# Graph attention on one core: TensorE's 48 steps written out in place of a loop of 24 iterations over two steps

## The chip, the cores and the metric

The kernel runs on one core of a Trainium2 chip. The metric is device time in microseconds (us) of one execution, lower is better. Three runs of the kernel before gave 2946.25, 2947.62 and 2951.64 us; their median is 2947.62 us. The profile is of one further execution, which took 2936.34 us, with a span of 2934.8 us.

## What is computed

One graph-attention layer with eight heads over 6144 nodes, with a layer norm before it and a residual after it, all in float32 at the edges:

```python
h0 = max(layernorm(x), 0)                      # x: 6144 x 512
h  = einsum('ni,hif->hnf', h0, W)              # 8 heads, 64 features each
s1, s2 = einsum(h, a1), einsum(h, a2)          # per head and node
scores = leaky_relu(s1[:, :, None] + s2[:, None, :], 0.2)
scores = where(adj > 0, scores, -9e15)         # adj: 6144 x 6144 int32
out = einsum('hnm,hmf->hnf', softmax(scores), h)
return x + elu(out, heads side by side)        # 6144 x 512
```

Almost all the work is the last einsum with its masked weights: for each head a 6144 x 6144 matrix of weights times a 6144 x 64 matrix.

## The kernel before, in words

**Stages.** Three short stages come first: the norm, h and the scores; exponentials per node; and the scaled right-hand sides, which are written to the scratch tensor `parts_dram`. The main stage begins at some 436 us of the span and fills the rest. Since exp(leaky_relu(a + b)) is one product of per-node factors where a + b is positive and another where it is negative, the main stage needs only two matrices of zeros and powers of two as weights, `b8` and `c8`, made from a comparison and the mask by bit operations.

**Steps.** The main stage is NS = 48 steps. A step is one head for one block of 8 tiles of 128 nodes (6 blocks x 8 heads). A step runs over 24 pairs of source tiles (`k`); for each pair TensorE does 32 matmuls (2 tiles x 8 destination tiles x 2 kinds of weight), 128 x 128 weights by 130 columns, all at line 1011. They add up in the 8 banks of PSUM, one per destination tile. With 8 opening matmuls (line 1033, they set the banks) a step has 776 matmuls. The first two pairs are done together, bank by bank, and so are the last two. The pairs come in three groups of 8 (`G` = 3, `UG` = 8).

**Who feeds whom.** ScalarE (line 824) and, for some pairs, VectorE (line 855) compare; there are 8 buffers for the results. VectorE makes `b8` (line 870) and `c8` (line 876) into 4 buffers each, so that it can be at most four pairs ahead of TensorE. At a step's end VectorE reads the banks (lines 895 and 902), and then spreads the finishing operations of that step over the next one (lines 914 to 942), with one exponential by ScalarE (line 831) between pairs 13 and 14. In steps 0 to 38 VectorE also turns six pieces of `adj` into a mask for a later block (line 183), the first two of them behind pair 7. SyncE's queue issues in a written order: a load of `adj`, which waits for such a mask piece, and then a load of four pairs of `parts` (line 602, two buffers), again and again; once a step also a row of s1 and a transpose of the mask (line 187). GpSimd loads and stores the residual's rows once per block, that is every eighth step.

**TensorE's program.** It is the function `step(s)`, called for `2 * i` and `2 * i + 1` in a loop over `i` (line 1057, 24 iterations). There `s` is a register value, so each wait compares a semaphore with a register that is worked out ahead of it (lines 1004, 1006, 1031), and behind the waits of each pair stands an increment of a semaphore that nobody waits for (`own`, recorded at line 164). The row of `fill_parts` for line 1033 is also addressed through a register. There is an inner loop over the middle group, `pe.Fori(1, G - 1)` (line 1042); with G = 3 it has one iteration. The other engines have loops of their own over the steps, which the change leaves alone.

Of the kernel before, what the change touches and what calls it, by code (L numbers as in the profile page):

```python
# [5 lines left out]
def gat_kernel(nc, x, adj, w, a1, a2, out):  # L6
# [6 lines left out]

    N, D = x.shape
    H, _, F = w.shape
    P = 128
    KC = D // P
    HF = H * F
    FE = F + 1
# [5 lines left out]
    NS = NB * H  # L25
    UG = 8
    G = NU // UG
# [22 lines left out]
    with ExitStack() as ctx:  # L50
# [72 lines left out]
        for _ in range(5):  # L123
# [30 lines left out]
        fill_parts = em[:, :, :].rearrange("p t h -> p (t h)").bitcast(bf16)[:, 0:H * FE].rearrange(  # L154
            "p (h f) -> p h f", f=FE)
# [6 lines left out]
        def own(engine, kind):  # L162

            engine.sem_inc(passed[kind], 1)
# [28 lines left out]
        with ExitStack() as c1:  # L193
# [47 lines left out]
            def _(sp):  # L241
# [15 lines left out]
                def loads(i, first):  # L257
                    for k in range(PI):
                        n = PI * i + k

                        sp.wait_ge(hnt_psum, 2 * n + 2)
                        if not first:
                            own(nc.sync, "sp")
                        sp.dma_start(xin[:, k % 2], x_tiles[bass.ds(n, 1)].rearrange("u j e d -> (u j) e d")).then_inc(
                            x_ready[k % 2], 16)
                        if first and k == 0:
                            for c in range(1, KC):
                                load_w(c)
                        elif k % (PI // 2) == 0:
                            move_tile(2 * i + 2 * k // PI - 1, not first)  # L270
                        for _, c, q in unit_chunks(i, k):

                            sp.wait_ge(mask1_ready, q + 1)
                            sp.dma_start(adj_in[:, c % 2], adj_tiles[bass.ds(i, 1), k // 3, :, c * AC:(c + 1) * AC]
                                         .rearrange("u j m -> (u j) m")).then_inc(adj1_ready[c % 2], 16)
# [5 lines left out]
                for c, (rows, ready, _, free, count) in enumerate(last_chunks):  # L281
                    sp.wait_ge(free, count)
                    sp.dma_start(rows, adj_tiles[BT // 2, BT % 2, :, c * AC:(c + 1) * AC]).then_inc(ready, 16)
                    if c == 1:
                        move_tile(BT - 1, False)
# [707 lines left out]
        @block.tensor  # L993
        def _(pe):
            nc.tensor.sem_inc(pair_done, PD0)
            pe.wait_ge(fill_ready, 3)

            def step(s):
                def wait_for(g, k):

                    now = UG * (G * s + g) + k
                    if k % CH == 0:
                        pe.wait_ge(parts_ready[k // CH], 16 * (G * s + g + 1))
                    pe.wait_ge(b_ready, now + 1)
                    if k % 2 == 0:
                        pe.wait_ge(c_ready, C0 + CS * s + (UG // 2) * g + k // 2 + 1)
                    own(nc.tensor, "pe")

                def products(k, e, t, stop):
                    for which, of in enumerate((b8, c8)):  # L1010
                        last = nc.tensor.matmul(  # L1011
                            bank[t][:, which * HALF:(which + 1) * HALF], of[:, k % RING, t * P:(t + 1) * P, e],
                            parts[:, k // CH, k % CH, e, which, :], start=False,
                            stop=stop and which == 1, skip_group_check=True)
                    return last

                def pairs(g, ks):
                    for k in ks:
                        wait_for(g, k)
                        for e in range(2):  # L1020
                            for t in range(BT):
                                last = products(k, e, t, False)
                        last.then_inc(pair_done, 1)


                for k in range(FIRST):
                    wait_for(0, k)
                for t in range(BT):

                    if t % 2 == 0:  # L1030
                        pe.wait_ge(acc_read, TP * s + t // 2 + 1)
                        own(nc.tensor, "pe")
                    nc.tensor.matmul(  # L1033
                        bank[t][:, HALF:2 * HALF].rearrange("p (l f) -> p l f", l=2), tiny[:],
                        fill_parts[:, bass.ds(s & (H - 1), 1), :].broadcast_to([P, 2, FE]), start=True, stop=False,
                        skip_group_check=True)
                    for k in range(FIRST):
                        for e in range(2):
                            last = products(k, e, t, False)
                last.then_inc(pair_done, FIRST)  # L1040
                pairs(0, range(FIRST, UG))
                with pe.Fori(1, G - 1) as g:
                    pairs(g, range(UG))
                pairs(G - 1, range(UG - LAST))

                for k in range(UG - LAST, UG):
                    wait_for(G - 1, k)
                for t in range(BT):
                    for k in range(UG - LAST, UG):
                        for e in range(2):  # L1050
                            last = products(k, e, t, k == UG - 1 and e == 1)
                    if t < BT - 1:
                        last.then_inc(banks_done, 1)
                    else:
                        last.then_inc(pair_done, LAST)

            with pe.Fori(0, NS // 2) as i:
                for odd in range(2):
                    step(2 * i + odd)

        @block.gpsimd
        def _(pool):
# [42 lines left out]
```

## Time and profile before

| | us |
|---|---|
| median of three runs | 2947.62 |
| profiled execution | 2936.34 |
| its span | 2934.8 |
| TensorE busy with matmuls in it | 2491.7 (85%) |
| VectorE busy | 2336.8 (80%) |
| ScalarE busy | 2232.4 (76%) |

Busy time is summed over all stages. Matmuls overlap in their pipeline, so each lasts some 220 ns, while in an unbroken run one starts every 58 ns. Instructions of the engines' sequencers (register work, waits, branches) are not counted as busy; they are found under the engine's name with a q, as PEldq for TensorE's.

### The profile page before, as it was taken

How to read it: one execution, taken by the hardware profiler on the slowest of the kernel's cores; microseconds unless marked ns; L12 is line 12 of the kernel's file. 1: busy time of each engine (PE TensorE's matmuls, PEld its weight loads, DVE VectorE, ACT ScalarE, POOL GpSimd, SP SyncE). 2: the span in 40 equal slices, each digit the busy share in tenths (PEclk: the TensorE clock that was granted, in tenths of full speed). 3: DMA queues.
4: the chain of work that ended last, by engine and by line, in shares of the span. 5: the costliest groups of instructions: out<-in, count | busy, mean ns of one | idle time of the engine just before them, and what ended most of it. 6: DMA issues, size and time to landing. Idle time of an engine off the chain costs nothing.

```text
span 2934.8 us, 100400 instructions
## 1 busy us (share of the span) xinstructions
PE 2491.7 (85%) x38226; PEld 2365.8 (81%) x38226; DVE 2336.8 (80%) x3347; ACT 2232.4 (76%) x2221; POOL 180.1 (6%) x144
## 2 busy tenths in 40 slices
PE   7995009989889888988988988988888898999997
PEld 4553009889889888988988988988888898999997
DVE  4444988889878878887988987988887898888887
ACT  3332349879878779788887986978887888898985
POOL 1222750000000000000000000000000000000000
PEclk9998559999999999999999999999999999999999
DMA  5654565455546545446555565554564555242222
GB/s 169 195 181 124 181 229 163 149 147 153 152 142 209 141 139 168 135 136 210 151 147 146 150 176 165 164 150 139 153 192 135 154 162 137 79 139 82 82 76 74
DMA packets 389992, 438.44 MB, mean 149 GB/s; under 512 B 164720, under 2 KB 337136, under 8 KB 389616
## 3 DMA queue, kind: packets, MB, share of 16 engines
q1 hardware_dynamic: 382704, 407.22, 47.4%
q0 software_dynamic: 6912, 25.17, 2.3%
q8 instruction: 362, 5.93, 0.9%
q14 instruction: 14, 0.11, 0.0%
HBM read 356.25 MB, written 38.34 MB: 134 GB/s over the span
## 4 chain that ended last, share of the span: by engine, by line
PE 51%; DVE 9%; issue 9%; ACT 7%; DMA 6%; DVEq 2%; SPq 1%; ACTq 0%; POOL 0%; POOLq 0%
PE psum L1011 50%; ACT arena L824 7%; DMA arena<-parts_dram 5%; DVE arena L870 2%; DVE arena L876 2%; DVE arena L855 2%; DMA arena<-mask 1%; DVE scratch L902 1%; DVE mask L183 1%; PE psum L1033 1%; DVEq L870 1%; DVE scratch L914 1%; DVE scratch L895 0%; SPq L785 0%; ACTq L824 0%
## 5 line engine op out<-in xcount | busy, mean ns | idle before, releaser
L1011 PE MATMUL psum<-arena 128*128 128x130 f16 x36864 | 2244.0, 223 | 111.6 <-DMA arena<-parts_dram 82.3
L1011 PEld LDWEIGHTS psum<-arena 128*128 128x128 fp8e5 x36864 | 2215.5, 99 | 123.3 <-issue 121.6
L824 ACT ACTIVATE arena<-arena,neg_s 128x1024 int8 (+1 forms) x1968 | 2057.9, 1138 | 192.2 <-DVE arena L876 178.8
L870 DVE SCALAR_TENSOR_TENSOR arena<-arena,pattern 128x512 int32<-128x512 int32 x1152 | 834.9, 747 | 386.1 <-PE psum L1011 356.6
L876 DVE SCALAR_TENSOR_TENSOR arena<-arena 128x1024 int32<-128x1024 int32 x576 | 701.5, 1218 | 0.0
L1033 PE MATMUL psum<-em,tiny 128*128 x384 | 94.5, 246 | 287.3 <-DVE arena L876 191.9
L1033 PEld LDWEIGHTS psum<-em,tiny 128*128 128x128 bf16 x384 | 42.8, 111 | 296.9 <-issue 296.9
L855 DVE TENSOR_SCALAR arena<-arena,neg_s 128x1024 uint8 (+1 forms) x336 | 251.9, 750 | 0.0
L468 PE MATMUL psum<-scratch 128*128 128x512 f32 x384 | 208.3, 634 | 0.0
L831 ACT ACTIVATE scratch<-scratch,zero_col 128x512 f32<-128x512 f32 x48 | 34.6, 722 | 224.6 <-DVE scratch L925 224.6
L183 DVE TENSOR_SCALAR mask<-adj_bytes 128x1024 uint8<-128x1024 int32 x285 | 189.3, 682 | 12.9 <-DMA arena<-mask 10.8
L1073 POOL DMA_DIRECT2D out<-scratch x24 | 12.7, 534 | 2415.6 <-DVE scratch L942 2415.5
L465 PEld LDWEIGHTS psum<-scratch 128*128 128x128 f32 x384 | 70.8, 190 | 83.4 <-issue 82.5
L411 ACT COPY arena<-psum 128x512 f32 (+1 forms) x48 | 27.6, 575 | 95.6 <-PE psum L468 95.6
L895 DVE TENSOR_TENSOR scratch<-psum,coef 128x260 f32<-128x260 f32 x192 | 77.2, 423 | 9.3 <-PE psum L1011 4.3
L696 ACT CAST scratch<-scratch 128x1040 f16<-128x1040 f32 x32 | 34.3, 1080 | 61.2 <-DMA parts_dram<-scratch 31.9
L902 DVE TENSOR_TENSOR scratch<-scratch,psum 128x260 f32<-128x260 f32 x192 | 75.7, 415 | 0.0
L368 DVE COPY scratch<-psum 128x32 f32 (+1 forms) x24 | 4.6, 191 | 84.8 <-PE psum L465 84.8
L306 POOL TENSOR_TENSOR scratch<-scratch,arena 128x512 f32<-128x512 f32 x48 | 56.8, 1184 | 202.3 <-ACT arena L411 202.3
L636 POOL TENSOR_TENSOR scratch<-arena,fm 128x1040 f32 (+1 forms) x24 | 64.1, 2687 | 40.9 <-DVE scratch L629 16.4
L629 DVE TENSOR_TENSOR scratch<-scratch 128x1040 f16<-128x1040 f32 x24 | 59.4, 2499 | 8.5 <-ACT scratch L696 8.5
L468 PEld LDWEIGHTS psum<-scratch 128*128 128x128 f32 x384 | 58.3, 192 | 0.0
(78 smaller groups left out, 577.4 us busy)
## 6 DMA issues: line engine op xcount, KB each, us to landing
arena<-parts_dram SPq DMA_DIRECT2D x288, 520.0 KB, 4.9
adj_bytes<-in_adj SPq DMA_DIRECT2D x285, 512.0 KB, 4.0
arena<-s1t_dram SPq DMA_DIRECT2D x48, 512.0 KB, 4.5
parts_dram<-scratch SPq DMA_DIRECT2D x16, 1040.0 KB, 5.0
scratch<-in_x SPq DMA_DIRECT2D x24, 512.0 KB, 5.4
scratch<-in_x POOLq DMA_DIRECT2D x24, 512.0 KB, 6.3
out<-scratch POOLq DMA_DIRECT2D x24, 512.0 KB, 8.0
parts_dram<-adj_bytes SPq DMA_DIRECT2D x8, 1040.0 KB, 4.8
```

Source lines behind the costliest of these rows:

```text
L183: return nc.vector.tensor_scalar(mask[:, bass.ts(chunk, AC)], rows, 0.0, float(TOP), ALU.is_gt, ALU.mult)
L465: last_s = nc.tensor.matmul(bank[4][:, e * 2 * H:(e + 1) * 2 * H], hn_t[:, k % 2, c, e, :], v_sb[:, c, :], start=(c == 0), stop=(c == KC - ...
L468: last = nc.tensor.matmul(bank[2 + e][:, :], hn_t[:, k % 2, c, e, :], w_sb[:, c, :], start=(c == 0), stop=(c == KC - 1))
L636: nc.gpsimd.tensor_tensor(f_scaled[:, k % 3], hx[:, bass.ds(2 * u, 2)], factor(fm, u), ALU.mult).then_inc(scaled_ready[1], 1)
L824: nc.scalar.activation(cmps[:, k % CRING, :, e], s1b[:, bass.ds(s & 1, 1), :].rearrange("p a n -> p (a n)"), ACT.Sign, bias=neg_s2[:, 2 * ...
L855: nc.vector.tensor_scalar(cmp8[:, k % CRING, :, 1], s1b[:, bass.ds(s & 1, 1), :].rearrange("p a n -> p (a n)"), neg_s2[:, 2 * k + 1:2 * k ...
L870: nc.vector.scalar_tensor_tensor(out=b32[:, k % RING, :], in0=cmp32[:, k % CRING, :], scalar=pattern32[:, bass.ds(k * H + (s & (H - 1)), 1 ...
L876: nc.vector.scalar_tensor_tensor(out=c32[:, k % RING:k % RING + 2, :].rearrange("p a n -> p (a n)"), in0=cmp32[:, k % CRING:k % CRING + 2, ...
L895: nc.vector.tensor_tensor(c_sums[:, 2 * i:2 * i + 2, :], halves(i, 1), coef[:, bass.ds(last & (H - 1), 1), bass.ds(BT * block_of(last) + 2 ...
L902: nc.vector.tensor_tensor(c_sums[:, 2 * i:2 * i + 2, :], c_sums[:, 2 * i:2 * i + 2, :], halves(i, 0), ALU.add).then_inc(acc_read, 1)
L1011: last = nc.tensor.matmul(bank[t][:, which * HALF:(which + 1) * HALF], of[:, k % RING, t * P:(t + 1) * P, e], parts[:, k // CH, k % CH, e, ...
L1033: nc.tensor.matmul(bank[t][:, HALF:2 * HALF].rearrange("p (l f) -> p l f", l=2), tiny[:], fill_parts[:, bass.ds(s & (H - 1), 1), :].broadc ...
```

## The change

TensorE's `step` is called 48 times with a plain number, so that the program holds all 48 steps one behind the other; the loop's branch goes, the waits compare with constants, the two `own` calls and the register address of `fill_parts` go, and the inner loop of one iteration is a Python loop. The matmuls, their order and what each waits for are the same. Nothing changes on the other engines.

```diff
@@ wait_for(g, k)
                     if k % 2 == 0:
                         pe.wait_ge(c_ready, C0 + CS * s + (UG // 2) * g + k // 2 + 1)
-                    own(nc.tensor, "pe")
@@ step(s)
                     if t % 2 == 0:
                         pe.wait_ge(acc_read, TP * s + t // 2 + 1)
-                        own(nc.tensor, "pe")
                     nc.tensor.matmul(
                         bank[t][:, HALF:2 * HALF].rearrange("p (l f) -> p l f", l=2), tiny[:],
-                        fill_parts[:, bass.ds(s & (H - 1), 1), :].broadcast_to([P, 2, FE]), start=True, stop=False,
+                        fill_parts[:, s & (H - 1), None, :].broadcast_to([P, 2, FE]), start=True, stop=False,
                         skip_group_check=True)
...
-                with pe.Fori(1, G - 1) as g:
+                for g in range(1, G - 1):
                     pairs(g, range(UG))
...
-            with pe.Fori(0, NS // 2) as i:
-                for odd in range(2):
-                    step(2 * i + odd)
+            for s in range(NS):
+                step(s)
```

## Rows read from the trace of the kernel before

**Rows 1.** Waits of TensorE over the span: us in total, times, longest.
```profile
PE psum L1033 <- DVE arena L876: 191.9, 6, 165.2
PE psum L1033 <- issue: 94.9, 18, 6.0
PE psum L1011 <- DMA arena<-parts_dram: 82.3, 32, 4.9
```
**Rows 2.** Branches of TensorE's two loops, outer, inner: ns min/median/max, first and last.
```profile
L1057 PEldq COMPARE_BRANCH  x24: 67/5346/5804, 532.5 to 2916.1; - x24
...
L1042 PEldq COMPARE_BRANCH  x48: 67/67/74, 468.1 to 2901.3; - x48
```
**Rows 3.** Windows from TensorE's last matmul before each taken branch to its next.
```profile
533.63:538.92 5.29, 0.00 (x0) 0.01 (x1) 4.30 (x8) 4.49 (x5) 0.00 (x0) 0.89 0.75 161
...
2821.51:2825.36 3.85, 0.00 (x1) 0.01 (x1) 3.68 (x8) 3.85 (x4) 0.00 (x0) 0.92 0.49 143
sum 121.47, PE 0.07 PEld 0.15 DVE 96.38 ACT 114.11 POOL 0.00; mean PE 0.00 PEld 0.01 DVE 4.19 ACT 4.96 POOL 0.00
```
**Rows 4.** TensorE in order of time, a step behind the branch (step 24).
```profile
1697.90 0.28 PE L1033 MATMUL psum<-em,tiny 128*128 x1 [5.72 <-issue]
1697.98 1.07 PE L1011 MATMUL psum<-arena 128*128 128x130 f16 x8
...
1717.66 31.37 PE L1011 MATMUL psum<-arena 128*128 128x130 f16 x512 [2.46 <-DMA arena<-parts_dram]
```
**Rows 5.** The same for a step with no branch before it (step 23).
```profile
1644.54 0.23 PE L1033 MATMUL psum<-em,tiny 128*128 x1
1644.61 0.63 PE L1011 MATMUL psum<-arena 128*128 128x130 f16 x8
...
1649.12 11.26 PE L1011 MATMUL psum<-arena 128*128 128x130 f16 x192 [0.20 <-DVE arena L876]
1662.40 29.78 PE L1011 MATMUL psum<-arena 128*128 128x130 f16 x512 [2.03 <-DMA arena<-parts_dram]
```
**Rows 6.** Windows, steps behind a branch: 2, 4, ... 36, each whole.
```profile
538.92:588.88 49.96, 47.92 (x777) 47.56 (x777) 39.67 (x56) 37.13 (x37) 0.00 (x0) 0.94 0.45 139
...
sum 906.24, PE 863.53 PEld 856.42 DVE 714.50 ACT 684.41 POOL 8.45; mean PE 47.97 PEld 47.58 DVE 39.69 ACT 38.02 POOL 0.47
```
**Rows 7.** Windows, the others: steps 3, 5, ... 37, without the branch that follows.
```profile
588.88:636.14 47.26, 45.39 (x777) 44.91 (x776) 43.99 (x64) 43.28 (x43) 0.00 (x0) 1.00 0.55 162
...
900.52:954.54 54.02, 47.43 (x776) 46.80 (x776) 44.10 (x64) 45.13 (x44) 2.12 (x4) 0.94 0.71 224
...
1644.54:1692.18 47.64, 45.40 (x776) 44.93 (x776) 43.98 (x64) 43.03 (x42) 0.00 (x0) 1.00 0.56 163
...
sum 892.84, PE 830.94 PEld 821.81 DVE 792.13 ACT 788.27 POOL 8.48; mean PE 46.16 PEld 45.66 DVE 44.01 ACT 43.79 POOL 0.47
```
**Rows 8.** Windows near the end, without masks: steps 40, 42, 44, 46; then step 43.
```profile
sum 185.99, PE 185.97 PEld 185.35 DVE 148.08 ACT 157.27 POOL 2.12; mean PE 46.49 PEld 46.34 DVE 37.02 ACT 39.32 POOL 0.53
...
2680.26:2725.74 45.48, 45.24 (x777) 44.91 (x776) 40.72 (x58) 43.39 (x43) 0.00 (x0) 1.00 0.29 85
```
**Rows 9.** All engines in order of time, middle of step 23's first group.
```profile
1655.49 1.25 DVE L183 TENSOR_SCALAR mask<-adj_bytes 128x1024 uint8<-128x1024 int32 x2
1656.41 0.34 SPq L785 DMA_DIRECT2D adj_bytes<-in_adj  x1
1657.19 0.40 SPq L602 DMA_DIRECT2D arena<-parts_dram  x1
1660.49 0.72 ACT L831 ACTIVATE scratch<-scratch,zero_col 128x512 f32<-128x512 f32 x1 [4.61 <-DVE scratch L925]
```
**Rows 10.** TensorE's sequencer instructions of `own`: ns min/median/max, first and last.
```profile
L164 PEldq EVENT_SEMAPHORE  x1344: 51/51/51, 435.2 to 2912.7; - x192
```
**Rows 11.** DMA queues: packets, MB, share; first of 1490 to 1594 us, then the page's whole span.
```profile
q8 instruction: 15, 0.25, 1.0%
...
q8 instruction: 362, 5.93, 0.9%
```

## The prediction

> **What bounds the kernel now.** I read the waits of TensorE first, then what its sequencer does at the places they name, then windows step by step. Of the waits only three kinds are long [rows 1]. The six for VectorE at line 1033 hold one of 165.2 us, which is the start of the main stage; the other five, 26.7 us, and the 18 put down to "issue", 94.9 us, are one thing: together 121.6 us in 23 places, all at the start of an even step, where the loop jumps back. The records of TensorE's sequencer show it: the branch of line 1057 takes 5.35 us in the median when it is taken and 67 ns in the one case when it isn't [rows 2]. The sequencer reaches the first one at 532.5 us while the matmuls go on until 533.6, so 1.1 us of it is covered and TensorE stands for the rest. From the last matmul before each taken branch to the next matmul the 23 windows sum to 121.47 us, 5.3 to 6.0 us each in the stretch with masks and 3.7 to 3.9 us behind it [rows 3].
>
> The second thing is the step behind the branch. It begins at half speed: eight matmuls start over 1.07 us where they take 0.63 in a step without a branch before it [rows 4, 5]; the granted clock is 0.94 over such a step and 1.00 over one without a branch before it [rows 6, 7], so the two rates are its levels of 1.2 and 2.4 GHz, and what came before the fall was the wait at the branch. Then comes a second wait, in both kinds of step, at the ninth pair: 2.46 and 2.03 us [rows 4, 5]. It hangs on a chain that starts with TensorE's first two pairs: VectorE goes on to pair 7, makes the first mask pieces (1655.5 us), SyncE's queue then issues a load of `adj` and behind it the load of `parts` (1657.2), and TensorE goes on at 1662.40 [rows 5, 9]. It is 17.9 us from the step's start to there in step 23 and 19.8 in step 24 [rows 4, 5]: the slow first pairs move the whole chain. Last, in some steps the clock falls again behind that second wait: 512 matmuls take 31.37 us in place of 29.78 [rows 4, 5]. I find this in 6 of the 18 even steps from 2 to 36 and in 2 of the odd ones outside the residual's transfers (below).
>
> **The change part by part.** *The 23 taken branches.* They go. TensorE's next work is then ready: steps 3, 5, ... follow their predecessors with no branch and start at once (step 23 with no wait before it [rows 5]), although VectorE reads the same banks at the same point. Removed: 121.5 us [rows 3]. One end of this term is that figure. The other would be that something else makes TensorE wait at these starts; the nearest rows say at most 0.2 us (the wait at the third pair [rows 5]), 5 us in all. I take 121.5.
>
> *The slow start of even steps.* Steps 2 to 36 take 906.24 us in 18 windows, 50.35 each [rows 6]. The 18 steps without a branch before them take 892.84 us, but four of these (9, 17, 25, 33; 53.8 to 54.9 us, one is shown) are slowed by GpSimd's transfers of the residual once a block, at DMA busy 0.7 in place of 0.56 [rows 7]. The other 14 have (892.84 - 4 x 54.2) / 14 = 48.3 us; the typical one, with no fall of the clock, 47.8 (47.26 and 47.64 are shown). An even step without its branch should be one of these: between 48.3, if the clock falls as often in it, and 47.8. I take the middle, 48.1: 18 x 2.25 = 40.5 us. Steps 40 to 46 take 46.5 each and their odd neighbours 45.48 [rows 8]: 4 x 1.0 = 4 us; step 38, which is half of the one kind and half of the other, 1 us. Sum 45.5 us. The four block steps keep their price, since the transfers are released by work of the step before and hit the same place.
>
> *The `own` increments, the register work and the inner loop.* 1344 increments of 51 ns are 68.5 us of the sequencer [rows 10], 48 inner branches of 67 ns 3.2 us [rows 2]. What hides them is the work queued before them: the sequencer is 1.1 us ahead of the matmuls when it reaches the branch, and runs of 512 matmuls with 16 such places in them hold 58.2 ns a matmul [rows 5]. Uncovered they can be only where the queue is empty, behind the two or three waits of a step: 0.1 us each would be some 10 us in all. Since the waits now stand at the matmuls or at some other instruction, the restart could as well be later by as much. Taken at 0, ends 10 us either way.
>
> *What gets late next.* The cover for everything else was never the branch: in odd steps VectorE is busy 43.98 us of 47.64 and ScalarE 43.0 [rows 7], and ScalarE has a pause of 4.61 us in each for its exponential [rows 9]. Both fit into 47.8, but with 4 us to spare, not more. The next limit is the chain to the ninth pair, which is in the 47.8 already.
>
> Sum: 121.5 + 45.5 = 167 us. The profiled execution, 2936.34 us (span 2934.8, so 1.5 outside it), would go to 2769. The median of the runs is 11 us above the profiled one; I take the same 167 off it, since the branches are as many: 2780.6, said as 2780.
>
> **The rivals.** *A: the waits move.* Back to back, steps leave VectorE, ScalarE and the queues no 5.7 us to recover: in the pauses VectorE did 4.19 us of work and ScalarE 4.96 [rows 3]. Or the second wait, then in every step with nothing to break the rhythm, brings the clock down each time. Either way the even steps keep their 50.35 us and only the pauses go: 2947.6 - 121.5 = 2826. If the clock fell in all 36 steps with masks, at 1.6 us each, it would be 2780 + 57 = 2837. For it: the narrow 4 us. Against it: both kinds of step begin their last 512 matmuls in the same state (VectorE four pairs ahead, the most its buffers allow), and the odd steps show what follows such a start without a pause.
>
> *B: slower, by the supply of the program.* A queue brings 15 blocks of program in the 104 us of two steps, 362 in all [rows 11]. If the straight program's blocks came late, each would stop TensorE as the branch does now. The place is every boundary between blocks, the price so much per block: 360 blocks at 0.46 us take the whole gain, at 1 us each the time is 2947.6 - 167 + 360 = 3140. For it: the branch shows that a missing block costs 5 us. Against it: 15 blocks in each pair of steps mean that the loop's body is fetched anew each time already, and inside it no wait points to it. The Trainium skill (Runtime: NRT & Kernel Launch, Instruction fetch mechanics) says that the next block is fetched while the present one runs and that this is mostly hidden; the trace agrees, with no stop inside the two steps.
>
> *C: no change.* The branch itself is cheap, and its 5.35 us are a wait that TensorE has anyway, so that it only changes its name: 23 x 0.07 us (the inner branch, [rows 2]) = 1.5 us, so 2946. The Trainium skill (Advanced Engine Details and Errata, Control Flow Timing) gives about 108 ns for a compare-and-branch, by which the sum would be 2.5 us; the row of 5346 ns does not bear it out for this branch, while the inner one, at 67 ns, is nearer. Against C: odd steps start with no wait.
>
> **How the numbers follow.** Forecast 0.74, A 0.18, B 0.03, C 0.03, and 0.02 for a gain beyond the range. The low end is the forecast less 10 us for the register work and less 14 for even steps at the best odd one's 47.26 us: 2756. The high end takes in A: 2837. No change from before can be told within some 0.2%, 6 us; so faster 0.94, same 0.03, slower 0.03.
>
> **What would show it.** No branch record of 5 us at all on TensorE; even and odd steps alike at 47.6 to 48.3 us with masks and 45.5 without; PEclk at 1.00 in the first pairs of each step; the wait at the ninth pair still there, 2.0 us, some 17.9 us into the step; about as many program blocks as before. Wrong in the first part if matmul groups show "issue" waits in the middle of steps (B); wrong in the second if that wait grows beyond 4 us or the runs of 512 take 31.4 us in most steps (A).

## The result, and the profile after

The kernel after takes 2737.93 us in the median of four runs (2736.44 to 2741.8), the kernel before 2949.63 us in four runs beside it (2946.25 to 2953.24): ratio 0.9284, 95% interval 0.9268 to 0.9301. That is 211.7 us gained where 167 were forecast, and the time lies below the range (2756 to 2837). The profiled execution took 2739.14 us, 197.2 us less than the one of before; the other 14.5 us of the 211.7 are the distance of the profiled executions from their medians (before 13.3 below, after 1.2 above).

The page of after: the span, busy time of the engines, TensorE's clock in 40 slices, and the queue that brings the program (packets, MB, share). Behind the three early stages the clock row has a 9 in every slice but the last; so it had before, since a slice of 68 us averages the slow stretches away, and only windows tell the two apart.
```profile
span 2737.6 us, 97328 instructions
...
PE 2432.6 (89%) x38226; PEld 2311.1 (84%) x38226; DVE 2336.0 (85%) x3347; ACT 2229.0 (81%) x2221; POOL 180.8 (7%) x144
...
PEclk9999557999999999999999999999999999999998
...
q8 instruction: 297, 4.87, 0.7%
```
The waits of TensorE after (against [rows 1]). The 18 waits put down to "issue" are gone and one wait is left at the opening matmuls, the start of the main stage. Waits for `parts` went from 82.3 us in 32 to 79.5 in 44 over the whole span: more places, less in each.
```profile
PE psum L1031 <- DVE arena L876: 165.5, 1, 165.5
PE psum L1010 <- DMA arena<-parts_dram: 79.5, 44, 6.4
...
PE psum L1010 <- DVE arena L876: 17.5, 46, 0.4
```
Windows of whole even steps 2 to 36 after (against [rows 6]): length, then busy time of PE, PEld, DVE, ACT and POOL, TensorE's granted clock, DMA share, GB/s. The step that took 49.96 us at clock 0.94 takes 46.52 at 1.00.
```profile
530.11:576.63 46.52, 45.24 (x780) 44.92 (x777) 44.00 (x64) 43.16 (x43) 0.00 (x0) 1.00 0.59 168
...
sum 856.47, PE 819.35 PEld 813.30 DVE 792.12 ACT 781.20 POOL 8.45; mean PE 45.52 PEld 45.18 DVE 44.01 ACT 43.40 POOL 0.47
```
The odd steps 3 to 37 after (against [rows 7]). The first was 47.26 us; it, too, is shorter, though it never had a branch in front.
```profile
576.63:623.33 46.70, 45.24 (x780) 44.91 (x777) 43.99 (x64) 43.54 (x43) 0.00 (x0) 1.00 0.56 164
...
sum 877.28, PE 824.50 PEld 817.91 DVE 792.23 ACT 782.95 POOL 8.49; mean PE 45.81 PEld 45.44 DVE 44.01 ACT 43.50 POOL 0.47
```
The same view for the 14 odd steps outside the residual's transfers, first before, then after:
```profile
sum 676.00, PE 639.90 PEld 633.27 DVE 615.69 ACT 609.33 POOL 0.00; mean PE 45.71 PEld 45.23 DVE 43.98 ACT 43.52 POOL 0.00
```
```profile
sum 659.34, PE 635.02 PEld 630.44 DVE 615.71 ACT 605.68 POOL 0.00; mean PE 45.36 PEld 45.03 DVE 43.98 ACT 43.26 POOL 0.00
```
The steps without masks 40 to 46 after (against [rows 8]):
```profile
sum 181.84, PE 180.30 PEld 179.70 DVE 162.46 ACT 173.03 POOL 2.12; mean PE 45.08 PEld 44.93 DVE 40.62 ACT 43.26 POOL 0.53
```
The windows of all 48 steps add up to this account of the two profiled executions:

| us | before | after | gain | forecast |
|---|---|---|---|---|
| standing at 23 branches | 121.5 | 0 | 121.5 | 121.5 |
| even steps 2 to 36 | 906.2 | 856.5 | 49.8 | 40.5 |
| 14 odd steps | 676.0 | 659.3 | 16.7 | 0 |
| odd steps 9, 17, 25, 33 | 216.8 | 217.9 | -1.1 | 0 |
| steps 0, 1, 38 | 146.3 | 141.8 | 4.5 | 1 |
| steps 39 to 47 | 414.3 | 409.5 | 4.8 | 4 |
| sum | 2481.1 | 2285.0 | 196.1 | 167 |

What the forecast lacked is 16.7 us in odd steps and 9.3 in even ones. Both sit mostly in the wait at the ninth pair. In the 18 even steps it sums to 42.3 us before and 30.1 after, the rest of these steps to 863.9 and 826.3 (2.1 us each). Of these 2.1 us, 1.6 are the slow start (the first 72 matmuls take 6.33 us before and 4.74 after); part of the rest is the fall of the clock behind the ninth pair, found in 6 of these steps before and in 3 after. In the 14 odd steps the clock falls so in 2 and in 1, the wait goes from 33.3 to 19.1 us, and the rest from 642.7 to 640.2. The chain behind it is seen in a step of after, all engines in order of time (start, duration, engine and line; in brackets the idle time before and what ended it). Step 29 starts at 1830.77 us: the mask piece at +10.9, the load of `adj` (L785) at +11.85, the load of `parts` (L602) at +12.61, TensorE again at +17.07. SyncE issues that load 12.63 us into an odd step in either kernel (median), but TensorE goes on at +18.1 before and at +17.1 after.
```profile
1835.51 11.26 PE L1010 MATMUL psum<-arena 128*128 128x130 f16 x192 [0.39 <-DVE arena L876]
...
1841.70 1.25 DVE L183 TENSOR_SCALAR mask<-adj_bytes 128x1024 uint8<-128x1024 int32 x2
1842.62 0.34 SPq L785 DMA_DIRECT2D adj_bytes<-in_adj  x1
1843.38 0.40 SPq L602 DMA_DIRECT2D arena<-parts_dram  x1
...
1847.84 1.33 PE L1010 MATMUL psum<-arena 128*128 128x130 f16 x20 [1.07 <-DMA arena<-parts_dram]
```
The chain of waits (start, duration, what) at one such place before (step 23) and after (step 29). Two pieces shrink: the load (4.89 to 4.41 us) and the "issue" between its end and TensorE's restart (0.32 to 0.05). The second does so in every step. The first holds for odd steps only: over the 14 of them the load takes 5.21 us in the mean before and 4.68 after, over the 18 even ones 4.92 and 5.00. In even steps the wait is shorter because it begins later: TensorE runs out of work 2.9 us behind the load's issue before and 3.4 us after.
```profile
1657.19 4.89 DMA arena<-parts_dram
1662.08 0.32 issue
1662.40 27.93 PE psum L1011 x480
```
```profile
1843.38 4.41 DMA arena<-parts_dram
1847.79 0.05 issue
1847.84 29.79 PE psum L1010 x512
```

### The profile page after: what moved, and what is told of

It reads as the page before. It is cut to its first block, busy times and chain, and to the rows that moved or that the text cites. A ratio compares the mean times of both kernels' runs of the same rounds, so it can differ in the third digit from the quotient of the medians.

```text
span 2737.6 us, 97328 instructions
## 1 busy us (share of the span) xinstructions
PE 2432.6 (89%) x38226; PEld 2311.1 (84%) x38226; DVE 2336.0 (85%) x3347; ACT 2229.0 (81%) x2221; POOL 180.8 (7%) x144
## 3 DMA queue, kind: packets, MB, share of 16 engines
q8 instruction: 297, 4.87, 0.7%
## 4 chain that ended last, share of the span: by engine, by line
PE 60%; DMA 9%; DVE 7%; issue 4%; ACT 2%; DVEq 1%; SPq 1%; ACTq 0%; POOL 0%; POOLq 0%
PE psum L1010 60%; DMA arena<-parts_dram 7%; ACT arena L824 2%; DMA arena<-mask 2%; DVE arena L876 2%; DVE scratch L902 1%; DVE arena L855 1%; DVE arena L870 1%; DVE scratch L895 1%; DVE mask L183 0%; DVEq L895 0%; DVEq L870 0%; SPq L602 0%; DVEq L855 0%; SPq L785 0%
## 5 line engine op out<-in xcount | busy, mean ns | idle before, releaser
L1010 PE MATMUL psum<-arena 128*128 128x130 f16 x36864 | 2187.6, 221 | 97.2 <-DMA arena<-parts_dram 79.5
L1010 PEld LDWEIGHTS psum<-arena 128*128 128x128 fp8e5 x36864 | 2164.4, 97 | 112.1 <-DMA arena<-parts_dram 87.3
L1031 PE MATMUL psum<-em,tiny 128*128 128x130 bf16 x384 | 84.6, 220 | 165.6 <-DVE arena L876 165.5
L636 POOL TENSOR_TENSOR scratch<-arena,fm 128x1040 f32 (+1 forms) x24 | 64.1, 2687 | 40.1 <-DVE scratch L629 16.4
```

What stands on the lines that cost most here:

```text
L636: nc.gpsimd.tensor_tensor(f_scaled[:, k % 3], hx[:, bass.ds(2 * u, 2)], factor(fm, u), ALU.mult).then_inc(scaled_ready[1], 1)
L1010: last = nc.tensor.matmul(bank[t][:, which * HALF:(which + 1) * HALF], of[:, k % RING, t * P:(t + 1) * P, e], parts[:, k // CH, k % CH, e, ...
L1031: nc.tensor.matmul(bank[t][:, HALF:2 * HALF].rearrange("p (l f) -> p l f", l=2), tiny[:], fill_parts[:, s & (H - 1), None, :].broadcast_to ...
```

## The experiments

Two observations needed a cause. Why did odd steps gain? Theory "loop": the taken branch, through the program that it makes the chip fetch or its looped form, also slows the `parts` loads of both steps behind it. Its first rival, "pause": the regular stop lets VectorE, ScalarE and the queues bunch up, so any stop of that length would do it. A second, "instructions": the `own` increments and register compares delay each restart. A third, "place": the program or `parts_dram` merely lies elsewhere in memory. And is the branch's own price as large as [rows 3] say?

In all kernels named `c_...` the DMA transposes of the mask are plain copies of the same bytes, so their masks aren't the reference's; the work and its order are otherwise kept. `c_before` and `c_after` are the two kernels with this edit alone and are what the others are held against. "Pauses" are windows as in [rows 3]. Lines shift by a few between kernels.

```diff
-            return sp.dma_start_transpose(adj_t[...].bitcast(bf16), mask_units)
+            return sp.dma_start(adj_t[...].bitcast(bf16), mask_units.rearrange("p (u j) -> p u j", j=P))
```

| kernel | median us | ratio to before (95%) | pauses, us | even, odd step, us | ninth wait, even, odd |
|---|---|---|---|---|---|
| c_before | 2950.6 | 0.999 (0.997 to 1.002) | 120.9 | 50.57, 48.42 | 2.40, 2.46 |
| c_after | 2737.4 | 0.926 (0.922 to 0.931) | 0 | 47.45, 47.47 | 1.74, 1.62 |
| c_own | 2748.5 | 0.931 (0.926 to 0.935) | 0 | 47.61, 47.49 | 1.78, 1.69 |
| c_reg | 2740.1 | 0.927 (0.923 to 0.932) | 0 | 47.52, 47.61 | 1.69, 1.72 |
| c_pause | 2962.9 | 1.006 (1.004 to 1.008) | 175.7 | 49.73, 47.07 | 2.07, 1.28 |
| c_loop12 | 2848.3 | 0.966 (0.962 to 0.971) | 48.4 | 50.60 behind the branch, 48.19 else; 48.5 | 2.48 and 2.41; 2.5 |
| c_loop2 | 2758.1 | 0.935 (0.930 to 0.939) | 4.3 | 48.15, 47.77 | 2.08, 1.85 |
| c_before_pad | 2955.1 | 0.998 (0.996 to 1.000) | 123.1 | 51.26, 48.35 | 2.90, 2.29 |
| c_after_pad | 2736.5 | 0.925 (0.922 to 0.928) | 0 | 47.93, 47.17 | 1.86, 1.44 |
| c_before_shift | 3062.8 | 1.036 (1.031 to 1.041) | 177.1 | 52.43, 49.87 | 3.46, 3.09 |
| c_after_shift | 2750.2 | 0.933 (0.930 to 0.936) | 0 | 47.25, 47.61 | 1.54, 1.77 |
| c_own_shift | 2748.7 | 0.931 (0.929 to 0.934) | 0 | 47.38, 47.52 | 1.66, 1.73 |
| c_parts | 2667.5 | 0.905 (0.901 to 0.909) | 0 | 45.46, 45.46 | none |
| c_parts_loop | 2801.4 | 0.948 (0.945 to 0.951) | 99.4 | 47.17, 45.45 | none |

Medians are of 4 runs, for `c_before`, `c_pause` and `c_before_pad` of 10. Steps are means over 18 even and 14 odd ones of one profiled execution each; `after` itself has 47.58 and 47.10 us, with 1.67 and 1.37 of ninth wait. The odd steps differ by up to half a microsecond between straight kernels (47.07 to 47.61), so the 1.2 us that they gained in `after` is 0.9 with copies. The first group of rows:

> A base for the experiments: the kernel before, with each of the 56 transposes of the mask by DMA replaced by a plain DMA of the same 786 KB, which copies the mask's bytes without transposing them (so the masks used are not the reference's; all other work is the same). Both theories: the 23 taken branches keep their 5 us; 2900 to 2990 us.

> The changed kernel with the same plain copies in place of the transposes. Both theories: some 197 to 212 us under the base with the loop (c_before), as with transposes; if the transposes had a part in the gain (they run beside the branch at a step's start), 165 to 185 under it.

The pair repeats the result: 213.2 us apart, odd steps shorter too. So the transposes have no part in it. Windows of the 14 odd steps, `c_before` and then `c_after`:
```profile
sum 677.84, PE 640.38 PEld 633.74 DVE 616.03 ACT 610.35 POOL 0.00; mean PE 45.74 PEld 45.27 DVE 44.00 ACT 43.60 POOL 0.00
```
```profile
sum 664.59, PE 636.48 PEld 631.92 DVE 616.00 ACT 610.41 POOL 0.00; mean PE 45.46 PEld 45.14 DVE 44.00 ACT 43.60 POOL 0.00
```

**The increments and the registers.** `c_own` is `c_after` with both `own(nc.tensor, "pe")` back. `c_reg` keeps before's text but for the outer loop:

```diff
-            with pe.Fori(0, NS // 2) as i:
-                for odd in range(2):
-                    step(2 * i + odd)
+            with pe.Fori(0, 1) as z:
+                for s in range(NS):
+                    step(s + z)
```

> With plain copies in place of the transposes: the changed kernel with the own increments put back behind the waits; waits still on constants, no loops. Theory A as far as it is the 51 ns increment that delays a restart behind a wait: 4 to 12 us above c_after, restart at the ninth pair 0.05 to 0.1 us later. If the register work is what counts, or theory B: within 4 us of c_after. If the increment keeps the work behind a wait from being queued and so carries the whole 0.8 us: 27 above.

> With plain copies in place of the transposes: all 48 steps written out, but with the step's number still a register value (a loop of one iteration around all of them), so that every wait against a register, the own increments and the inner loop of one iteration stay; only the 23 taken branches go. Theory A (two causes: the branches with their slow starts are worth some 167 us, the register waits and own the other 30, 0.8 us a step at the ninth pair): 25 to 37 us above c_after, with the ninth pair's wait some 0.8 us longer than there. Theory B (all comes from the taken branches): within 6 us of c_after.

`c_reg` did not test what it was made for: a loop of one iteration gives a constant, and TensorE's sequencer has 94 register operations (`ALU_OP`) in its trace where `c_before` has 1845. It is `c_own` with the inner loop. The two lie 8 us apart, with nothing in their edits to account for the slower being the one with less; `c_own` is 11 us above `c_after`. With 128 more increments ahead of the main stage (`c_own_shift` and `c_after_shift`, below) that difference is gone (2748.7 and 2750.2). So 1344 increments have no price in the whole time that these runs can tell from where the program happens to lie. The profiles say where a little is spent: from the landing of the ninth pair's load to TensorE's restart it is 0.32 us in the median in every looped kernel, `c_loop2` with its single branch included, 0.14 in `c_own`, `c_own_shift` and `c_reg`, and 0.05 in the kernels with constants alone. So the register waits cost 0.18 us in such a restart (`c_loop2` against `c_reg`) and `own` 0.09. Over the 32 steps counted here 0.27 us each are some 9 of the 29 us that the forecast lacked. No kernel takes away the inner loop alone.

**A stop without a branch.** `c_pause` is `c_after` with a stop before every even step, made by two chained 512-byte loads of GpSimd's queue, released by TensorE's last pair:

```diff
             for s in range(NS):
+                if s % 2 == 0 and s > 0:
+                    pe.wait_ge(paused, 32 * (s // 2))
                 step(s)
```

> Plain copies in place of the transposes, steps written out as in c_after, but TensorE waits at each even step from 2 to 46 for two small chained loads by GpSimd's queue that start when the step before is done: a pause of some 4 to 6 us in the place of each of the 23 taken branches, with no jump and no fetch of program. Theory C (the pause is the cause of all, by the clock and by what it does to the transfers behind it): within 20 us of 2738 + 23 x pause + 50 us, at 5.3 us a pause 2910 to 2930, and the ninth pair's wait in the odd steps back at 2.0 us or more. Theory D (the jump, not the pause, makes the loads of parts slow, also in the odd step): the same slow start in the even steps, but the ninth pair's wait in the odd ones stays near 1.3 us, and the time is 15 to 20 us lower than by C.

Waits of TensorE, then windows of the even steps and of the 14 odd ones in `c_pause`:
```profile
PE psum L1033 <- DMA pause_tile<-in_x: 175.7, 23, 9.2
```
```profile
sum 895.13, PE 857.81 PEld 853.32 DVE 711.52 ACT 644.39 POOL 8.61; mean PE 47.66 PEld 47.41 DVE 39.53 ACT 35.80 POOL 0.48
```
```profile
sum 658.93, PE 635.65 PEld 628.60 DVE 618.17 ACT 603.87 POOL 0.00; mean PE 45.40 PEld 44.90 DVE 44.16 ACT 43.13 POOL 0.00
```
The stop of 7.6 us costs itself and 2.3 us in the step behind it (49.73 against 47.45 in `c_after`), 1.9 of them outside the ninth wait: the slow start belongs to standing still, whatever causes it. The time, 2962.9 us, is what the theory "pause" (C in the expectation) gave by its formula (2738 + 175.7 + 50 = 2964), so the time doesn't decide between the two. But the odd steps stay at 47.07, with the shortest ninth wait of all (1.28). "Pause" falls for the odd steps by this wait, which it had at 2.0 us or more.

**Fewer branches.** `c_loop12` runs 12 iterations over four steps, `c_loop2` two over 24:

```diff
-            with pe.Fori(0, NS // 2) as i:
-                for odd in range(2):
-                    step(2 * i + odd)
+            with pe.Fori(0, NS // 4) as i:
+                for part in range(4):
+                    step(4 * i + part)
```

> Plain copies in place of the transposes; the kernel before with 12 iterations over four steps in place of 24 over two: 11 taken branches. What c_reg showed (the whole gain of some 210 us belongs to the 23 branches) gives 12/23 of it: 2951 - 110 = 2841 us. Theory C: only the step behind a branch and perhaps the next one are slow; the third and fourth have the ninth pair's wait of c_after (1.0 to 1.4 us). If the size of the program or its place in memory sets the loads' time, all four kinds of step keep 2.0 us or more, and the time is 2850 to 2860.

> Plain copies in place of the transposes; the kernel before with 2 iterations over 24 steps: one taken branch. 2738 + 9 = 2747 us by the count of branches, with registers, own and inner loop as before. Theory of the memory's layout: 2760 or more.

TensorE's outer branch (ns, min/median/max with the one that isn't taken, first and last) in `c_before`, `c_loop12` and `c_loop2`:
```profile
L1057 PEldq COMPARE_BRANCH  x24: 67/5352/6072, 530.9 to 2920.1; - x24
```
```profile
L1057 PEldq COMPARE_BRANCH  x12: 67/4017/6124, 621.7 to 2821.8; - x12
```
```profile
L1057 PEldq COMPARE_BRANCH  x2: 67/2256/4445, 1598.0 to 2744.3; - x2
```
The 12 branches less of `c_loop12` are worth (2950.6 - 2848.3) / 12 = 8.5 us each, the next 10 are worth (2848.3 - 2758.1) / 10 = 9.0. Of that some 5.3 us are the standing (116.6 us less for 22 branches) and about 2 the slow start; the rest isn't split. `c_loop2` lies between the 2747 us of the count of branches and the 2760 of the other theory. In `c_loop12` the ninth wait is 2.48, 2.64, 2.41 and 2.44 us in the first to fourth step of an iteration: what slows it doesn't fade with the distance from the branch. Its fourth steps (9 of them) take 48.4 us, like those of the two-step loop:
```profile
sum 435.70, PE 411.75 PEld 407.48 DVE 396.03 ACT 393.01 POOL 0.00; mean PE 45.75 PEld 45.27 DVE 44.00 ACT 43.67 POOL 0.00
```
With two iterations it is 2.08 and 1.85, between loop and straight; of the distance to `c_reg` (1.69 and 1.72) 0.18 us are the register waits in the restart. Its loads are no slower than a straight kernel's (below), so the text of the looped form is not what slows them in `c_before` and `c_loop12`.

**Place in memory.** The pads shift `parts_dram` by two heads' rows (6.4 MB) within a larger tensor; the shifts put 128 increments ahead of TensorE's main stage. (The Trainium skill, Runtime: NRT & Kernel Launch, Instruction fetch mechanics, gives 256 instructions, 16 KiB, as one block of program, by which this moves the loop's body by half a block. The rows agree: the 4.87 MB in 297 packets of `after` are 16.4 KB each, and two of its steps, 3104 matmuls and weight loads, are 12.1 such blocks by an estimate with the page's 256, where 12 packets came.)

```diff
+            for _ in range(128):
+                own(nc.tensor, "pe")
             pe.wait_ge(fill_ready, 3)
```

> c_before with the scratch tensor parts_dram moved 6.4 MB on in memory (it is allocated two heads larger and the last eight used). If the place in memory makes the loop's loads of parts slow (5.3 to 5.6 us from issue to TensorE's restart, against 4.7 to 5.1 in the straight program): 15 to 25 us less, 2925 to 2935, and 5.0 us or less from issue to restart. If not: within 6 us of c_before's 2951 and 5.3 to 5.6 us.

> c_after with parts_dram moved by the same 6.4 MB. By the theory of the place in memory it may come out slower by 10 to 25 us, with 5.3 us from issue to restart; without it within 5 us of 2737 and 4.9 to 5.1 us.

The pads move neither kernel beyond its own spread (2955.1 and 2736.5): where the data lies is not it.

> c_before with the same shift. Its body repeats at the same place of the program in each iteration, so that a fetch falls at the same place of each second step. If this is what makes its loads for the ninth pair slow: the time moves by more than 10 us, and the load's end in the odd steps from 4.6 to 5.0 us behind its issue to 4.2 or to over 5.2. If not: within 8 us of 2951, the spread of this kernel's runs, and the same 4.7.

> c_after with 128 idle increments put at the start of TensorE's part of the main stage, where it waits 165 us anyway: all later program moves by half a block, and the fetches fall at other places of each step. In the straight program the fetches drift through the steps, so that the share of loads that one falls on stays: within 5 us of 2737 by both theories.

> c_own with the same shift. If own has a price of its own at each restart: within 4 us of 2748. If the 2748 of c_own came from where its fetches fell: 2738 to 2744.

The expectations took the increments to be hidden in TensorE's long wait. They aren't: they run from 425 to 445 us of the span and delay the start of the main stage by 12 us in all three (the first step begins at some 445 us in place of 433). That is all that happens to `c_after`: 2750.2 less 12 is 2738. `c_own` even makes up for the delay (2748.5 and 2748.7), so its 11 us above `c_after` go with the place of its program and not with `own`. The looped kernel is hit: 2950.6 to 3062.8, so 100 us beside the delay. The profiled executions are 118 us apart beside it: pauses 56 us more (7.7 each in place of 5.3), even steps 33, odd steps 20, the other steps 8. Its branches, pause windows and one chain of waits:
```profile
L1059 PEldq COMPARE_BRANCH  x24: 67/3699/4780, 543.2 to 3050.8; - x24
```
```profile
544.28:551.46 7.18, 0.00 (x1) 0.00 (x1) 4.31 (x8) 6.09 (x7) 0.00 (x0) 0.74 0.93 217
...
sum 177.13, PE 0.08 PEld 0.10 DVE 98.83 ACT 147.76 POOL 0.00; mean PE 0.00 PEld 0.00 DVE 4.30 ACT 6.42 POOL 0.00
```
```profile
1727.80 6.57 DMA arena<-parts_dram
1734.37 0.32 issue
1734.70 29.52 PE psum L1013 x480
```
The branch record itself is shorter (3.70 against 5.35 us), yet TensorE stands longer, since it now stands twice. In the stop before step 8 the branch ends at 878.1 us, the sequencer gets through its first register instructions up to 879.3, and the first matmul comes at 883.0. A packet of the program's queue starts between 878.2 and 883.0 us (last line):
```profile
L1059 PEldq COMPARE_BRANCH  x1: 3740/3740/3740, 874.4 to 874.4; - x1
...
L1035 PEldq FUSED_REGOPS  x1: 51/51/51, 879.3 to 879.3; - x1
...
L1035 PE MATMUL psum<-em,tiny x1: 290/290/290, 883.0 to 883.0; 128*128 x1
...
q8 instruction: 1, 0.02, 1.9%
```
All 23 stops of `c_before_shift` are like this: one packet starts during the branch's record, one behind it, and from the last register instruction to the matmul it is 3.6 us in the median, where it is 0.06 in `c_before`. There both packets start during the record in the first 19 of 23. That fits a body that begins shortly before a boundary of blocks, so that the next block, too, is waited for.

The load for the ninth pair takes longer as well, 6.00 us in the mean of 32 steps against 5.13 in `c_before` (the one above 6.57). The trace shows what goes with it: a packet of the program's queue overlaps this load in all 32 steps, and in `c_before` in none. For the load above, from 1727.5 to 1734.4 us:
```profile
q8 instruction: 1, 0.02, 0.9%
```
The straight kernels have both kinds of load side by side. In `c_after` the 13 with such a packet take 5.45 us in the mean, the 19 without 4.72; in `after` it is 5.38 and 4.50, and in all eight kernels without a loop 5.2 to 5.6 against 4.4 to 4.7. So a fetch of program lengthens a load that it meets, by 0.6 to 1.0 us, and in `c_before_shift` one meets each of these loads. But this is not what slowed the loads of `before`, which no packet meets and which still take 5.05 us in the mean (`c_before` 5.13, `c_before_pad` 5.33). `c_loop2` has 5.35 and 4.56 like a straight kernel, `c_loop12` 5.27 and 5.24. What makes the loads slow in the loops with many branches stays open.

**Taking the ninth wait away.** SyncE's queue issues a load of `adj`, which waits for a mask piece, ahead of `parts`. `c_parts` is `c_after`, and `c_parts_loop` is `c_before`, with that order turned round, each load still behind its own wait:

```diff
+                        if not (first and start):
+                            sp.wait_ge(pair_done, UG * (G * s + g) + CH * j + CH)
+                            own(nc.sync, "sp")
+                            load_parts(s & (H - 1), 2 * g + j, j)
                         if with_adj:
...
-                        if not (first and start):
-                            sp.wait_ge(pair_done, UG * (G * s + g) + CH * j + CH)
-                            own(nc.sync, "sp")
-                            load_parts(s & (H - 1), 2 * g + j, j)
```

> c_after with SyncE's queue issuing each load of parts ahead of the load of adj that stood before it, so that the load for the ninth pair no longer waits for a mask piece. The wait at the ninth pair (50 us in 32 steps outside the residual's transfers of the changed kernel) should go, and with it the falls of the clock behind it: 2670 to 2700 us. If the limit is not this order but VectorE's or ScalarE's work, the wait changes its name and the time stays within 10 us of 2738.

> Plain copies in place of the transposes; the loop of 24 iterations as before, with the loads of parts issued ahead of the loads of adj as in c_parts. It takes the wait at the ninth pair out of both forms, so that its distance to c_parts (2667 us) is the branch alone. If a taken branch is worth its 5.3 us of standing and 2.2 us of half speed: 23 x 7.3 to 7.5, 2835 to 2842 us, and the rest of the gain of the change (30 to 40 us) was the slower loads for the ninth pair. If the branch itself costs more in the timed runs (8.7 us each, as 23, 11 and 1 branches gave 2951, 2848 and 2758): 2860 to 2870.

In `c_parts`, the waits, and the windows of the even steps:
```profile
PE psum L1031 <- DVE arena L876: 164.2, 1, 164.2
PE psum L1010 <- DVE arena L876: 40.6, 51, 6.9
```
```profile
523.97:569.42 45.45, 45.06 (x779) 44.91 (x777) 43.90 (x64) 43.36 (x43) 0.00 (x0) 1.00 0.60 171
...
sum 818.27, PE 811.35 PEld 808.65 DVE 790.36 ACT 774.04 POOL 8.46; mean PE 45.07 PEld 44.93 DVE 43.91 ACT 43.00 POOL 0.47
```
In `c_parts_loop`, its branch, then the pauses, then the 14 odd steps:
```profile
L1057 PEldq COMPARE_BRANCH  x24: 67/4087/5242, 523.1 to 2782.2; - x24
```
```profile
sum 99.36, PE 0.08 PEld 0.17 DVE 93.53 ACT 98.29 POOL 0.00; mean PE 0.00 PEld 0.01 DVE 4.07 ACT 4.27 POOL 0.00
```
```profile
sum 636.34, PE 633.40 PEld 628.83 DVE 614.51 ACT 609.68 POOL 0.00; mean PE 45.24 PEld 44.92 DVE 43.89 ACT 43.55 POOL 0.00
```
Both came out below what was expected, `c_parts_loop` by 34 us or more: the stops are shorter (4.3 us each in place of 5.3) and the slow start is cheaper. This is the clearest separation. With no ninth wait to slow, odd steps are alike with and without the loop (45.45 and 45.46 us), and the gain of writing the steps out is 133.9 us, 5.8 per branch: in the profiles 99.4 standing, 30.9 in even steps (1.7 each, the slow start without a ninth wait) and 6.9 at the end. With the wait in place it is 213.2, 9.3 per branch. So the 79 us between are the order of the queue and the loop together: 21.5 us of longer pauses, and the rest in steps that hang on the load. `c_parts` is also the fastest of all kernels here, 70 us below `c_after`. The new order with the transposes of the real mask wasn't run.

## Why the prediction missed on the low side

**The 23 branches: right.** 121.5 us standing, all gone; nothing took their place at the step's start (no "issue" wait after, step 3 follows with none). `c_pause` shows that it was time bought for nothing, not a recovery that others needed.

**The slow start: right in kind and size.** Outside the ninth wait an even step lost 2.1 us, and `c_pause` brings 1.9 back without a branch. Behind the first step the clock is 1.00 at each step's start; behind the ninth wait it still falls in 4 of the 32 steps, where it fell in 8.

**"An even step without its branch should be one of these": this step failed.** It took the loop's odd steps, 47.8 to 48.3 us, for steps free of the loop. They weren't: written out they take 47.10 in the mean themselves (46.70 the one shown), and even ones 47.58 (46.52 the one shown). It took 48.1 for the even steps and left the odd ones at their 48.3. It cost the forecast 9.3 us in even steps and 16.7 in odd ones. The wait at the ninth pair was carried over as a constant, as "in the 47.8 already"; it measured 1.67 and 1.37 us in place of 2.35 and 2.38. The trace of before gave little warning: the two steps shown differ (2.03 and 2.46 us [rows 4, 5]), but the means of even and odd steps were alike. The range has the same fault: its low end rests on the loop's best odd step. (Its 14 us for that are 15 by its own figures, 18 x 0.84.)

**The increments and registers, "taken at 0, ends 10 us either way": wrong value, good bounds.** A restart behind the load is 0.27 us quicker with constants and without `own`, some 9 us in all by the profiles. The rest of the shorter wait has two parts. In even steps it is the slow start, which is gone: TensorE ran out of work 2.9 us behind the load's issue, as in `c_pause`, and does so 3.4 us behind it now. In odd steps it is a load quicker by 0.5 us (0.4 with copies), some 7 us over 14 steps, and its cause stays open: the pads exclude the place of the data, `c_pause` the stop, `c_loop2` the registers and `own`, and no fetch of program meets these loads before.

**Profiled against timed.** "I take the same 167 off it, since the branches are as many." As many, but not at one price: the runs of before beside all these kernels spread over 2931 to 2971 us, those of after over 2736.4 to 2741.8. The profiled execution of before was 13 us under its median, and the gain in the medians is larger by about that. That is a mis-sized term, not a separate cause.

**The rivals.** A (waits move, 2826) fell: even steps are not 50.35 but 47.6, and the clock falls behind the ninth wait in fewer steps than before, not in more. C (no change) fell. B (late program blocks in a straight program) fell for this kernel: no wait inside steps carries "issue". But its idea, that a block missing in the sequencer stops TensorE and that the place of the boundaries matters, holds for the loop, and by 100 us (`c_before_shift`). In the straight kernel blocks cost something in another way, through the loads that they meet (5.38 us in place of 4.50, in 13 of 32 steps). "About as many program blocks as before" was wrong too: 297 against 362 [rows 11]. Taking branches away at nearly the same number of instructions shows what they cost: `c_loop2` fetches 310 blocks where `c_before` fetches 362, so (362 - 310) / 22 = 2.4 blocks per branch that a straight run doesn't fetch. The queue shows it for two steps of after, 12 where there were 15:
```profile
q8 instruction: 12, 0.20, 0.8%
```
The measured branches are far dearer than the 67 ns of those that aren't taken [rows 2]. The Trainium skill (Runtime: NRT & Kernel Launch, Instruction fetch mechanics) has a jump whose target isn't on hand stall the engine until it is fetched; the trace agrees, with 3.7 to 5.4 us (medians by kernel), and adds that a second stall can follow close behind it (`c_before_shift`).

## What to carry to other kernels

Where a loop's body is long, read the branch's own record in the sequencer and the window from the last matmul before it to the first behind it: here a taken branch cost 4 to 8 us of standing, some 2 us of slow clock in the step behind it, and more again where that step hangs on a load, so writing 48 steps out was worth 7%. Don't take a neighbouring step of the same loop as the undisturbed reference, and before costing a wait as fixed, see what is issued ahead of the load that it hangs on: turning two loads round was worth another 70 us in the runs with copies.

## What the runs showed of the chip that was not expected

- The same looped program, moved by 128 increments, takes 100 us more beside the 12 us by which they delay the main stage, while the straight one takes only the delay. A looped kernel's time is thus partly a matter of where its body begins, and two looped versions a few per cent apart may differ in that alone.
- A branch record can get shorter (5.35 to 3.70 us) while the stop that it stands for gets longer (5.3 to 7.7 us): a second wait for program, 3.6 us in the median, has no record of its own.
- A load of 520 KB that a packet of the program's queue meets takes 0.6 to 1.0 us longer (means, in eight kernels without a loop).
- The branch's record is 4.09 us in `c_parts_loop` and in the median of the 11 taken ones of `c_loop12`, in place of 5.35. In `c_before` two packets of program start during each of the first 19 records; in `c_loop12` it is one in all 11, in `c_parts_loop` one in 15 of 23. Whether that is the cause wasn't tested.
- The kernel before and `c_before` vary from run to run by 20 to 40 us (2931 to 2971, 2940 to 2963), the straight kernels without a stop by at most 9 (in 4 runs each). The branch alone doesn't explain it: `c_parts_loop` varies by 4.5, and `c_pause`, which has no branch, by 18.
